# Graph attention on one core: GpSimd's fetches scheduled one by one, and result rows filled early and added to

### What is the reference?

```python
mask = adj.astype(jnp.float32) + jnp.eye(n, dtype=jnp.float32)
q = (h @ Wq.T + bq).reshape(n, N_HEADS, D_K)       # k, v likewise
scores = jnp.einsum('nhd,mhd->hnm', q, k) / jnp.sqrt(jnp.float32(D_K))
scores = jnp.where(mask[None, :, :] == 0, jnp.float32(-1000000000.0), scores)
attn = jax.nn.softmax(scores, axis=-1)
ctx = jnp.einsum('hnm,mhd->nhd', attn, v).reshape(n, D_MODEL)
attn_out = ctx @ Wo.T + bo
h1 = _layer_norm(h + attn_out, ln1_g, ln1_b)
ff = jax.nn.relu(h1 @ W1.T + b1) @ W2.T + b2
h2 = _layer_norm(h1 + ff, ln2_g, ln2_b)
```

### What was edited?

GpSimd's gathers are placed by single fetches: each fetch goes to the first step that is open to its tile, and on to the next one when a step is full, at 8 fetches in an odd step and 5 in an even one, but no later than two steps before the tile is scored. Before, a whole tile stood in one step. From step 11 on the fetches of steps 11, 12, 13, ... to 29 were 21, 0, 6, 0, 20, 0, 7, 0, 12, 0, 11, 3, 17, 0, 7, 0, 13, 0, 4; they become 8, 9, 8, 5, 8, 5, 8, 5, 8, 5, 8, 3, 8, 5, 8, 5, 8, 5, 2.

Before the first scatter the queue of SyncE fills all 4096 rows of the result with the last layer norm's offset (32 transfers of 128 KB, behind the last loads of the matrix). The scatters then add to these rows, and VectorE's addition of the offset goes.

```diff
+    ODD_STEP, EVEN_STEP = 8, 5
+    fetches = {}
+    last = 0
+    for n in range(T):
+        for i in range(-1, cap[n]):
+            last = max(last, n - 4, min(n - 2, ring_after[n] + 1), LISTED[group_of[n]])
+            while 4 <= last < n - 2 and len(fetches.get(last, ())) >= (ODD_STEP if last % 2 else EVEN_STEP):
+                last += 1
+            fetches.setdefault(last, []).append((n, i))
...
+            sp.wait_ge(layers_in, LAYERS_IN)
+            for t in range(T):
+                sp.dma_start(out[t * P:(t + 1) * P, :], be2_sb[:, :]).then_inc(out_begun, 16)
...
-            def gather(n):
-                s, u, c = sorted_at[n], ring_at[n], cap[n]
-                pool.wait_ge(rec_made, group_of[n] + 1)
-                wait(pool, ctx_ready, max(ring_after[n], n - GB) + 1)
-                wait(pool, x_kept, max(ring_after[n], n - GB) + 1)
-                pool.indirect_dma_start(ring[:, u:u + 2, :].rearrange("p u n -> p (u n)"), None, rec_dram,
...
-                for i in range(c):
+            def fetch(n, i):
+                s, u = sorted_at[n], ring_at[n]
+                if i < 0:
+                    pool.wait_ge(rec_made, group_of[n] + 1)
+                    wait(pool, ctx_ready, max(ring_after[n], n - GB) + 1)
+                    wait(pool, x_kept, max(ring_after[n], n - GB) + 1)
+                    pool.indirect_dma_start(ring[:, u:u + 2, :].rearrange("p u n -> p (u n)"), None, rec_dram,
...
+                else:
                     pool.indirect_dma_start(ring[:, u + 2 + i, :], None, kv_rows,
...
                 n = u * UNIT + k
                 pool.wait_ge(out_ready, n + 1)
+                pool.wait_ge(out_begun, 16 * T)
                 pool.indirect_dma_start(out, bass.IndirectOffsetOnAxis(rec[:, sorted_at[n], S:S + 1], 0), y_sb[:, u % YB, k, :],
-                                        None, bounds_check=N - 1, oob_is_err=False).then_inc(y_out[u % YB * UNIT + k], 16)
+                                        None, bounds_check=N - 1, oob_is_err=True, compute_op=ALU.add)\
+                    .then_inc(y_out[u % YB * UNIT + k], 16)
...
-                for m in range(T):
-                    if gather_step[m] == n:
-                        gather(m)
+                for tile, i in fetches.get(n, ()):
+                    fetch(tile, i)
...
-                nc.vector.tensor_tensor(y, y, g2_sb[:, :], ALU.mult).then_inc(gained, 1)
-                dve.wait_ge(gained, n + 1)
-                nc.vector.tensor_tensor(y, y, be2_sb[:, :], ALU.add).then_inc(out_ready, 1)
+                nc.vector.tensor_tensor(y, y, g2_sb[:, :], ALU.mult).then_inc(out_ready, 1)
```

More of the change, by code:

```diff
@@ L294, in graph_attention_kernel @@
         y_ready = sem("y_ready")
-        gained = sem("gained")
+        out_begun = sem("out_begun")
         out_ready = sem("out_ready")
@@ L520, in rec_store @@
                 pool.dma_start(rec_dram[j * P:(j + 1) * P, D:4 * D], rec_out_sb[j % JB]).then_inc(rec_out[j % JB], 16)
-            def gather(n):
-                s, u, c = sorted_at[n], ring_at[n], cap[n]
-                pool.wait_ge(rec_made, group_of[n] + 1)
-                wait(pool, ctx_ready, max(ring_after[n], n - GB) + 1)
-                wait(pool, x_kept, max(ring_after[n], n - GB) + 1)
-                pool.indirect_dma_start(ring[:, u:u + 2, :].rearrange("p u n -> p (u n)"), None, rec_dram,
-                                        bass.IndirectOffsetOnAxis(rec[:, s, S:S + 1], 0),
-                                        bounds_check=N - 1, oob_is_err=False).then_inc(rows_in[n % GB], 16)
-                for i in range(c):
+            def fetch(n, i):
[5 more added lines that the diff above has]
+                    pool.indirect_dma_start(ring[:, u:u + 2, :].rearrange("p u n -> p (u n)"), None, rec_dram,
+                                            bass.IndirectOffsetOnAxis(rec[:, s, S:S + 1], 0),
+                                            bounds_check=N - 1, oob_is_err=False).then_inc(rows_in[n % GB], 16)
+                else:
                     pool.indirect_dma_start(ring[:, u + 2 + i, :], None, kv_rows,
```

### What did one profiled run look like?

The page is one execution under the profiler, slowest core; times in us unless marked ns, Lnnn a source line. Parts: engine busy times, 40 slices in busy tenths (PEclk is TensorE's granted clock), DMA queues, the critical chain, the costliest instruction groups (busy, mean ns, idle before and its releaser), DMA issues.

```text
span 668.5 us, 8453 instructions
## 1 busy us (share of the span) xinstructions
PE 514.9 (77%) x2354; PEld 392.1 (59%) x2354; DVE 479.5 (72%) x1150; ACT 319.3 (48%) x673; POOL 367.1 (55%) x389
## 2 busy tenths in 40 slices
PE   2999998805554379885969688999997777999990
PEld 1656655603332267673757567777785565787880
DVE  7565647638798977999949998998863899950112
ACT  1433443415554346765682432555653543646541
POOL 6411221157734548863772288888787888621113
PEclk9999999858767688896997888999999787999996
DMA  7999999999999647876891045445652353300001
GB/s 237 374 406 417 409 412 414 397 401 358 411 409 383 257 147 252 314 272 217 324 244 53 13 125 174 124 132 152 183 163 66 117 161 107 102 17 17 17 18 48
DMA packets 49137, 147.78 MB, mean 221 GB/s; under 512 B 13055, under 2 KB 24077, under 8 KB 40897
## 3 DMA queue, kind: packets, MB, share of 16 engines
q0 software_dynamic: 23792, 71.94, 31.8%
q1 hardware_dynamic: 25296, 75.26, 29.9%
HBM read 141.32 MB, written 20.97 MB: 243 GB/s over the span
## 4 chain that ended last, share of the span: by engine, by line
DVE 39%; PE 33%; DMA 11%; issue 8%; ACT 4%; POOL 2%; POOLq 0%; SPq 0%; DVEq 0%; ACTq 0%
PE bank L1246 10%; PE bank L1232 7%; DVE score L946 5%; DVE ring L945 5%; DVE ring L965 5%; DMA adj_i_sb<-in_adj 5%; DVE ring L969 4%; PE bank L1123 4%; DMA ring<-in_xT 4%; PE bank L1141 3%; PE bank L1211 2%; PE bank L1171 2%; DVE ring L765 2%; PE bank L1125 2%; POOL ring L531 2%
## 5 line engine op out<-in xcount | busy, mean ns | idle before, releaser
L531 POOL DMA_INDIRECT ring<-rec_scratch,rec x172 | 220.8, 1284 | 52.6 <-issue 52.6
L592 ACT ACTIVATE adj_b_sb<-adj_i_sb 128x2048 bf16<-128x2048 int32 x64 | 121.9, 1907 | 94.7 <-DMA adj_i_sb<-in_adj 93.6
L1232 PE MATMUL bank<-h1T,w_sb 128*128 128x256 f32 x512 | 127.5, 402 | 15.6 <-ACT uT L666 15.6
L1246 PE MATMUL bank<-w_sb,uT 128*128 128x256 f32 x512 | 121.7, 393 | 3.5 <-ACT uT L666 3.4
L1232 PEld LDWEIGHTS bank<-h1T,w_sb 128*128 128x128 f32 x512 | 101.7, 203 | 34.5 <-issue 20.0
L1246 PEld LDWEIGHTS bank<-w_sb,uT 128*128 128x128 f32 x512 | 98.3, 197 | 19.4 <-ACT uT L666 6.3
L1141 PE MATMUL bank<-adj_b_sb,bit_diag 128*128 128x256 bf16 x512 | 77.1, 313 | 25.6 <-DVE adj_b_sb L781 20.8
L666 ACT ACTIVATE uT<-bank,cols 128x256 f32<-128x256 f32 x128 | 58.0, 475 | 72.8 <-PE bank L1232 72.8
L1141 PEld LDWEIGHTS bank<-adj_b_sb,bit_diag 128*128 128x128 bf16 x512 | 56.4, 112 | 43.0 <-issue 23.6
L1123 PE MATMUL bank<-early,ring 128*128 128x512 f32 x128 | 64.2, 626 | 15.6 <-DMA early<-in_bv 12.1
L945 DVE TENSOR_TENSOR ring<-ring 128x1280 f32<-128x1280 f32 (+6 forms) x32 | 59.3, 1854 | 10.7 <-DMA ring<-rec_scratch,rec 10.7
(11 more groups left out here) (145 smaller groups left out, 707.3 us busy)
## 6 DMA issues: line engine op xcount, KB each, us to landing
adj_i_sb<-in_adj SPq DMA_DIRECT2D x64, 1024.0 KB, 9.7
rec_scratch<-y_sb POOLq DMA_DIRECT2D x12, 384.0 KB, 7.2
ring<-in_xT SPq DMA_DIRECT2D x32, 128.0 KB, 12.3
rec_scratch<-uT POOLq DMA_DIRECT2D x10, 384.0 KB, 8.0
rec_scratch<-ring POOLq DMA_DIRECT2D x10, 384.0 KB, 7.3
ring<-rec_scratch,rec POOLq DMA_INDIRECT x204, 5.4
rec_scratch<-in_x POOLq DMA_DIRECT2D x8, 384.0 KB, 9.3
w_sb<-in_w1T SPq DMA_DIRECT2D x1, 1024.0 KB, 12.3
```

The lines of the kernel that those rows point to most:

```text
L531: pool.indirect_dma_start(ring[:, u + 2 + i, :], None, kv_rows, bass.IndirectOffsetOnAxis(rec[:, s, i:i + 1], 0), bounds_check=2 * N - 1, ...
L592: nc.scalar.activation(adj_b_sb[:, i % BB, :], adj_i_sb[:, i % AB, :], ACT.Square, accum_out=row_sum[:, t, half:half + 1]).then_inc(adj_ca ...
L1232: ins = nc.tensor.matmul(ff1_ps_at(u, f), w1_sb[:, k, f * P:(f + 1) * P], h1T[:, k, :], start=k == 0, stop=k == KD - 1)
L1246: nc.tensor.matmul(ff2_bank(u, i)[:, 0:D], uT[:, f, i * P:(i + 1) * P], w2_sb[:, f, :], start=f == 0, stop=False)
```

### How fast was the old version?

| | |
|---|---|
| time, median of 3 runs | 668.65 us (667.58 to 671.63) |
| profiled execution: its time, its span | 670.2 us, 668.5 us |
| TensorE, VectorE, ScalarE, GpSimd busy | 514.9, 479.5, 319.3, 367.1 us |
| VectorE by fortieths of the span, the last 20 | 4 9 9 9 8 9 9 8 8 6 3 8 9 9 9 5 0 1 1 2 |
| GpSimd by fortieths of the span, the last 20 | 7 2 2 8 8 8 8 8 7 8 7 8 8 8 6 2 1 1 1 3 |
| transfers, GB/s, fortieths 20 to 23 (334 to 401 us) | 244, 53, 13, 125; the highest of all is 417 |

### What did the forecast say?

The prediction took GpSimd to set the pace from 380 to 520 us. It summed 9 - 2 + 2.5 - 1.5 to about 8 us faster and forecast 661 us, between 650 and 671.

### Did it help?

Run time went up by 0.57%.

The changed kernel takes 673.47 us (670.64 to 676.27) against 668.65 us before: a ratio of 1.0057, 95% interval 1.003 to 1.0084. By the ratio it is slower by about 4 us, where 8 us less was forecast. The profiled execution took 670.74 us, at the low end of its runs, with a span of 669.0 us.

What follows compares the result with a forecast made beforehand.

Steps and rivals of the forecast that it cites:

- GpSimd sets the pace from 380 to 520 us: Where the change acts, GpSimd issues one thing after another, about 1.31 us each, and VectorE waits 18.9 us for two roots.
- The root at 518 comes 9 us sooner: Seven fetches of 1.31 us no longer stand between the root at 379.44 and that at 518.26, which comes 9 us sooner.
- the three fetches that were to move into the idle stretch: Three fetches of a later tile move ahead of the root at 379.44, into GpSimd's 22.30 us with nothing to do.
- About 2 us return: Of the 9 us, about 2 come back as a wait at the next roots, as the same fetches must still be issued.
- The dropped addition is worth 2.5 us: VectorE's addition is 0.43 us a tile; only some six of 32 fall where VectorE sets the pace, 2.5 us gained.
- The adding scatters cost 1.5 us, at the last one: Adding scatters read before they write; 1.5 us was allowed for this at the last scatter.
- the way to the other side: Fill ends at 390, seven fetches gain nothing, adding scatters cost GpSimd 0.5 us more each: about 676 us; slower by over 1%: 0.13.
- The filling holds GpSimd little: Filling the 4 MB result, estimated 15 to 25 us between 351 and 385 us, ends near the root at 379, holding GpSimd little.

### Why was the prediction wrong?

GpSimd works through one fixed list: the inverse roots of the layer norms (`rstd`, for which VectorE waits before it computes `shift`), the fetches of tiles into the ring, and the scatters of finished tiles. A root is called here by the step of the pipeline in which it stands, or by its time in the kernel before.

**The main cause.** The changed kernel is about 4 us slower, because its adding scatters cost more than the new order and the dropped addition gain: an indirect scatter that adds takes GpSimd longer to issue than one that overwrites: 1.62 us instead of 1.04 us (medians). Between 380 and 570 us GpSimd issues one thing after another with about 0.3 us between two, with 14 scatters among them, and VectorE waits for roots that stand in that same list. 14 times 0.58 us is 8.1 us. With scatters that overwrite, all else kept, the changed kernel took 664.9 us instead of 673.5; that the bounds argument (`oob_is_err`) isn't the reason was shown by switching it in both kernels (671.2 us with 1.62 us a scatter, 670.1 us with 1.06). Against the first of these two, which differs from the kernel with overwriting scatters in the addition alone, the step is 6 us.

Where the time lies can be read from the profiled executions, when each span is cut at two roots of GpSimd, that of step 15 and that of step 29:

| kernel | until root 15 | root 15 to root 29 | to the end | span |
|---|---|---|---|---|
| before | 379.4 | 185.3 | 103.8 | 668.5 |
| changed | 382.2 | 186.9 | 100.0 | 669.0 |
| before with the new order alone | 381.7 | 183.6 | 98.8 | 664.1 |
| before with filling and adding scatters alone | 379.9 | 189.0 | 103.6 | 672.4 |
| changed, scatters overwrite, offset missing | 381.8 | 180.9 | 98.5 | 661.2 |
| before, addition left out, offset missing | 377.8 | 181.7 | 102.0 | 661.4 |

The last two columns are to be compared between kernels with the same order only: in the kernel before, root 29 is there 5 us before VectorE uses it (564.71 and 569.89 us), while with the new order VectorE waits for it. Differences of 1 to 2 us in the first column say nothing: at 311 us, where the kernel before, the one with filling and adding scatters and the one without the addition have done the same work, their root stands at 311.94, 313.22 and 311.25 us.

The step from overwriting to adding scatters costs 6.0 us in the middle column with the new order (180.9 to 186.9), and 7.3 us with the old one (181.7 to 189.0). With the new order the 14 scatters of this stretch take 31.4 us instead of 22.8, and the fetches of the tiles' own rows 16.0 instead of 18.0. About another 1.5 us lies behind it (98.5 to 100.0, and 102.0 to 103.6).

**GpSimd sets the pace from 380 to 520 us: right, and it held longer than was said.** It was read from its issues without a pause. In the changed kernel VectorE still waits for a root at 570 us. But the forecast did not price the scatters in that light.

**The root at 518 comes 9 us sooner: right in size, in part by luck.** With the new order alone it came at 509.3 us, 8.95 us sooner. Between root 15 and this one GpSimd issued 63 fetches instead of 70, seven fewer as forecast, and the stretch was 11.2 us shorter (127.7 instead of 138.8 us). Seven fetches at 1.31 us are 9.2 of these; the other 2 us, by which single fetches and scatters came out shorter or longer beside other work of VectorE, were not foreseen. And the three fetches that were to move into the idle stretch could not use it: the first of them needs a place in the ring that tile 13 holds until its values are summed (that last sum begins at 376.63 us in the changed kernel, and the fetch starts at 378.01). They stood ahead of the root of step 15, which with the order alone came 2.2 us later than before.

**About 2 us return: this step failed.** Nearly all returned. With the order alone the next root came 0.84 us sooner and the one after that 0.57 us later, and VectorE's waits for roots were 18.6 us instead of 18.9, five shorter ones for two long ones. The new order takes nothing off GpSimd's list; it moves fetches from ahead of one root to ahead of the next two, where VectorE had not waited before. The whole kernel gained 1.9 us by it, not the 7 us of the sum (9 less 2). Beside adding scatters it gained nothing that can be read: 672.5 us with the old order and 673.5 us with the new one.

**The dropped addition is worth 2.5 us: too small.** With the addition left out of the kernel before, and nothing else changed, it took 663.3 us, 6 us less. The forecast counted only the six additions that fall where VectorE sets the pace. Of the profiled execution's gain, 1.6 us lie ahead of root 15, and 0.7 of these were there at 311 us already, before the first addition. Then 3.6 us lie between root 15 and the root at 518, and there GpSimd's own instructions got shorter: the same 85 of them took 111.1 us instead of 114.6, though the mean of a neighbour's fetch hardly moved. Whether the additions themselves had lengthened them, or they now fell beside other work of VectorE, is not shown. The last 1.8 us lie where VectorE runs without a wait for a root, from the use of the root at 518 to that of root 29 (48.74 us instead of 50.55); the four additions that stand there are 1.7 us.

**The adding scatters cost 1.5 us, at the last one: this step failed, and it turned the sign.** A term for the issue was left out of the sum: 0.58 us for each of the 14 scatters in the stretch that GpSimd bounds. Half a microsecond a scatter was named only as part of the way to the other side, together with a late end of the filling, which did not come. There are 1.5 us behind the last roots, but the number is luck, for they come from the issues as well. The last scatter of the changed kernel, and of the changed kernel with scatters that overwrite:

```profile
660.56 1.56 POOL L566 DMA_INDIRECT out_h<-y_sb,rec  x1 [0.30 <-issue]
```

```profile
651.95 0.98 POOL L566 DMA_INDIRECT out_h<-y_sb,rec  x1 [0.31 <-issue]
```

Four scatters stand between the last root (651.98 and 645.65 us) and this one, so it starts 8.6 us behind that root instead of 6.3; from its start to the end of the span the kernel that adds takes 8.4 us and the other 9.2. So the landing of the last scatter is not what lengthened the end.

The 1.9 us of the order, the 6.3 us of the addition and the 9.4 us that filling and adding scatters cost on top of the dropped addition (672.5 against 663.3 us, by ratios 1.0047 - 0.9906) make 1.2 us more; measured were 3.8 us more, and 2.0 us more where the adding scatters had the bounds argument of before. Whether the gains of order and addition overlap can't be told from so small a difference.

**The filling holds GpSimd little: right, though it was timed too late.** It was issued from 334 us on, earlier than thought, and let the first scatter go at 363.8 us, 18 us before the next root. GpSimd stood 14.28 us for it in a stretch in which it had little else to do.

### What carries over to other kernels?

Before work is reordered on an engine that issues without a pause, ask what leaves its list: an order that takes nothing off it turned two long waits into five short ones here. Before work is moved from one engine into a transfer, price the issue of the transfer at the engine that issues it, once for every instruction in the stretch that this engine bounds, and not only the landing of the last one. And when a change has two parts, run each of them alone: here the part that paid, the dropped addition (6 us), was paid for with filling and adding scatters that cost 9.

### What did the runs show of the hardware?

**An adding scatter makes more packets.** The software queue moved the same 71.94 MB in 23,792 packets before and in 26,864 with adding scatters, 96 more for each of 32, and a scatter's median from issue to landing rose from 2.5 to 3.9 us. The Trainium skill, in "DMA: Bandwidth & Descriptors", section "SWDGE vs HWDGE vs iDMA", says that transfers which accumulate can only be issued from GpSimd, where software builds the descriptors. No run here issued one from another engine; that GpSimd pays agrees with it, with 0.58 us more for each scatter. The Trainium skill, in "Collectives: The Full Stack", section "The bandwidth ceiling: the fold count and why AG ≠ RS ≠ AR", says of the reduce step of a ReduceScatter that its add needs two source reads and so two descriptors a chunk. More packets for the same bytes go that way, but they are 96 for 128 rows, fewer than one a row, and the bytes that the profile counts as read from HBM are 141.32 MB in both kernels, so the second read is not seen here. What the 96 packets are stays open.

**A large operation of VectorE can hold up one issue of GpSimd for its whole length.** In the changed kernel a scatter and a fetch of 5 us each stand beside two products over tiles with 16 neighbour slots. First GpSimd's timeline, then VectorE's:

```profile
383.40 5.03 POOL L566 DMA_INDIRECT out_h<-y_sb,rec  x1 [0.19 <-issue]
...
521.99 5.06 POOL L549 DMA_INDIRECT ring<-rec_scratch,rec  x1 [0.30 <-issue]
527.35 0.99 POOL L549 DMA_INDIRECT ring<-rec_scratch,rec  x1 [0.30 <-issue]
```

```profile
382.18 4.75 DVE L984 TENSOR_TENSOR ring<-ring,weight 128x4352 f32<-128x4352 f32 x1
...
521.48 4.69 DVE L964 TENSOR_TENSOR ring<-ring 128x4352 f32<-128x4352 f32 x1 [1.10 <-DMA ring<-rec_scratch,rec]
526.21 4.69 DVE L965 TENSOR_REDUCE score<-ring 128x136 f32<-128x4352 f32 x1
```

Both issues end 0.9 to 1.5 us after the product beside them (386.93 and 526.17 us). The reduction of the same length that follows does not hold up the fetch at 527.35 us (0.99 us).
